# Two-layer transformer kernel: one step list per engine, layer norm on DVE, causal mask of layer 0 on TensorE

## The diff under test

Each engine (and the DMA queue) has a step list of its own. The two instructions that normalize (LNN) go from GpSimd to DVE, and the statistics have two buffers. The normalized tokens, the attention output and the rotary products no longer share a buffer with the attention sums. In layer 0 the causal mask of the transposed scores is added by two products on TensorE ahead of exp (STM), where GpSimd cleared them after exp; the mask products of MAX are a step of their own (MXM). The high and low parts of layer 0's output weights (wo0) and layer 1's query, key and value weights (qkv1) go from GpSimd to ACT and DVE. The load of the table follows that of the first indices.

```diff
-PIECES = [("qkv0", "act", "dve"), ("wo0", "pool", "pool"), ("qkv1", "pool", "pool"),
+PIECES = [("qkv0", "act", "dve"), ("wo0", "act", "dve"), ("qkv1", "act", "dve"),
           ("wo1", "act", "pool")] \
...
+ORDERS = {
...
+    "pe": """
+        X:0 QK:0 V:0 X:1 MAX:0:0 MAX:0:1 WARM:11 MXM:0:0 WARM:1 MXM:0:1 WARM:3 MAX:0:2 MXM:0:2 MAX:0:3 G:0:0 MXM:0:3
+        MAX:0:4 MXM:0:4 WARM:0 WARM:9 WARM:2 MAX:0:5 WARM:8 MXM:0:5 WARM:12 MAX:0:6 MXM:0:6 WARM:6 MAX:0:7 MXM:0:7
+        G:0:1 NM:0 QK:1 WARM:5 ST:0:0 STM:0:0 WARM:13 WARM:10 ST:0:1 ST:0:2 STM:0:1 WARM:7 STM:0:2 WARM:4 ST:0:3
+        STM:0:3 ST:0:4 PV:0:0 STM:0:4 ST:0:5 D:0:0 STM:0:5 PV:0:1 MAX:1:0 MXM:1:0 ST:0:6 STM:0:6 MAX:1:1 MXM:1:1
+        PV:0:2 MAX:1:2 MXM:1:2 ST:0:7 STM:0:7 G:0:2 PV:0:3 MAX:1:3 MXM:1:3 V:1 MAX:1:4 MXM:1:4 MAX:1:5 MXM:1:5
+        MAX:1:6 MXM:1:6 MAX:1:7 MXM:1:7 G:0:3 NM:1 TR:0 G:0:4 D:0:1 ST:1:0 STM:1:0 ST:1:1 STM:1:1 ST:1:2 STM:1:2
+        OT:0 G:0:5 PV:1:0 ST:1:3 ST:1:4 STM:1:3 D:0:2 STM:1:4 ST:1:5 PV:1:1 STM:1:5 PROJ:0 PV:1:2 ST:1:6 ST:1:7
...
+    "act": """
+        CAST:0 VALUE:0:0 X:0 HI:qkv0 VALUE:0:1 VALUE:0:2 VALUE:0:3 VALUE:0:4 VALUE:0:5 VALUE:0:6 QK:0 VALUE:0:7
+        CAST:1 V:0 X:1 VALUE:1:0 VALUE:1:1 VALUE:1:2 VALUE:1:3 VALUE:1:4 HI:wo0 WHI:0 VALUE:1:5 CAST:2 VALUE:1:6
...
+    "dve": """
+        LNS:0 DIFF BIT:0:0 LNN:0 BIT:0:1 BIT:0:2 X:0 BIT:0:3 LO:qkv0 SELECT:0:0 CONST LNS:1 SELECT:0:1 SELECT:0:2
+        SELECT:0:3 LNN:1 QK:0 SELECT:0:4 BIT:1:0 SELECT:0:5 SELECT:0:6 BIT:1:1 X:1 SELECT:1:0 BIT:1:2 SELECT:1:1
+        BIT:1:3 SELECT:1:2 MAX:0:0 MAX:0:1 MAX:0:2 SELECT:1:3 BIT:2:0 SELECT:1:4 MAX:0:3 SELECT:1:5 MAX:0:4
+        SELECT:1:6 MAX:0:5 BIT:2:1 MAX:0:6 MAX:0:7 G:0:0 BIT:2:2 SELECT:2:0 BIT:2:3 SELECT:2:1 BIT:3:0 SELECT:2:2
+        QK:1 SELECT:2:3 SELECT:2:4 SELECT:2:5 SELECT:2:6 BIT:3:1 BIT:3:2 SELECT:3:0 BIT:3:3 SELECT:3:1 MAX:1:0
+        SELECT:3:2 G:0:1 MAX:1:1 MAX:1:2 SELECT:3:3 SELECT:3:4 BIT:4:0 SELECT:3:5 MAX:1:3 SELECT:3:6 MAX:1:4 MAX:1:5
...
+    "pool": """
+        LNS:0 LNS:1 WLO:0 WLO:1 H:0:0 WLO:2 WLO:3 H:0:1 H:0:2 H:0:3 WLO:4 H:0:4 H:0:5 LNS:2 LO:gu1_0 LO:gu1_1 H:1:0
+        H:1:1 ROT:2 H:1:2 H:1:3 H:1:4 H:1:5 LO:dn1_1 LO:dn1_0 LO:gu1_2 LNS:3 H:2:0 H:2:1 LO:gu1_3 G:2:3 LO:gu1_4
+        H:2:2 LO:dn1_2 G:2:4 LO:gu1_6 LO:dn1_3 LO:gu1_5 G:2:5 G:2:6 ROT:3 G:2:7 ST:2:0 ST:2:1 ST:2:2 G:2:8 LO:dn1_4
...
-SCHEDULE = [step(token) for token in STEPS.split()]
-assert len(set(SCHEDULE)) == len(SCHEDULE)
-AT = {s: i for i, s in enumerate(SCHEDULE)}
-UNITS = {s: i for i, s in enumerate([s for s in SCHEDULE if s[0] in UNIT_KINDS])}
-
-
-def order_of(kind, ok=lambda s: True):
-    return {s[1]: i for i, s in enumerate([s for s in SCHEDULE if s[0] == kind and ok(s)])}
+ORDER = {engine: [step(token) for token in tokens.split()] for engine, tokens in ORDERS.items()}
+assert all(len(set(steps)) == len(steps) for steps in ORDER.values())
+
+
+def order_of(engine, kind, ok=lambda s: True):
+    return {s[1:] if s[2] is not None else s[1]: i
+            for i, s in enumerate([s for s in ORDER[engine] if s[0] == kind and ok(s)])}
+
+
+UNITS = {s: i for i, s in enumerate([s for s in ORDER["pe"] if s[0] in UNIT_KINDS])}
+
+
+def filled_by(s):
+
+    kind, r, j = s
+    if kind == "MAX":
+        return ("MXM", r, j)
+    if kind == "ST" and r < B:
+        return ("STM", r, j)
+    return s
+
+
+FILLED = [s for s in ORDER["pe"] if s in {filled_by(u) for u in UNITS}]
+FILL = {u: FILLED.index(filled_by(u)) for u in UNITS}
+AT_DVE = {s: i for i, s in enumerate(ORDER["dve"])}
...
+        xn = sb("xn", [P, BLK, D])
+        o_tok = sb("o_tok", [P, BLK, D])
...
-        xn = pvT[:, 2:4, :]
-        ropet = pvT[:, :, :]
-        o_tok = pvT[:, 0:2, :]
...
+        ROPET = (combB[:, 0:4, :], rawC[:, 1, 0:4 * S].rearrange("p (a s) -> p a s", a=4))
...
         def unit_filled(eng, s):
-            eng.wait_ge(unit_ready, UNITS[s] + 1)
+            eng.wait_ge(unit_ready, FILL[s] + 1)
...
-            for kind, r, j in SCHEDULE:
+            for kind, r, j in ORDER["pe"]:
...
+                elif kind == "MXM":
+
+                    if r == 0 and j == 0:
+                        pe.wait_ge(masks_set, 2)
                     for r2 in range(2):
-                        diag = banks(s)[:, r2, :].rearrange("p (a c) -> p a c", c=P)[:, 0:4:3, :]
-                        mm = pe.matmul(diag, identb[:, :], maskb[:, :, :], start=False, stop=True,
-                                       skip_group_check=True)
+                        diag = banks(("MAX", r, j))[:, r2, :].rearrange("p (a c) -> p a c", c=P)[:, 0:4:3, :]
+                        mm = pe.matmul(diag, identb[:, :], maskb[:, 0:1, :].broadcast_to([P, 2, P]), start=False,
+                                       stop=True, skip_group_check=True)
                     mm.then_inc(unit_ready, 1)
...
-                                           start=True, stop=True)
+                                           start=kb == 1, stop=r >= B, skip_group_check=True)
+                    if r >= B:
+                        mm.then_inc(unit_ready, 1)
+                elif kind == "STM":
+
+                    for r2 in range(2):
+                        diag = banks(("ST", r, j))[:, r2, P:3 * P].rearrange("p (a c) -> p a c", c=P)
+                        mm = pe.matmul(diag, identb[:, :], maskb[:, 1:2, :].broadcast_to([P, 2, P]), start=False,
+                                       stop=True, skip_group_check=True)
                     mm.then_inc(unit_ready, 1)
                 elif kind == "PV":
 
-                    pe.wait_ge(masked, NPAIR * r + 2 * j + 2)
+                    if j == 0:
+                        unit_read(pe, ("V" if r < B else "VR", r, None))
+                    if r < B:
+                        unit_read(pe, ("ST", r, 2 * j))
+                        unit_read(pe, ("ST", r, 2 * j + 1))
+                    else:
+                        pe.wait_ge(masked, NPAIR * (r - B) + 2 * j + 2)
...
-                    if B <= r + 1 < R and r + 1 != B:
-
-                        act.wait_ge(qk_lo, r + 1 - B + 1)
...
+                elif kind == "LNN":
+                    dve.wait_ge(ln_rstd, 2 * r + 2)
+                    if r >= 1:
+                        unit_filled(dve, ("X", r - 1, None))
+                    for blk in range(BLK):
+                        last = dve.tensor_scalar(xn[:, blk, :], xt[:, r % B, blk, :], mv[:, r % 2, blk, 0:1],
+                                                 rstd[:, r % 2, blk:blk + 1], ALU.subtract, ALU.mult)
+                    last.then_inc(xn_done, 1)
...
-                elif kind == "LNN":
-                    pool.wait_ge(ln_rstd, 2 * r + 2)
-                    if r >= 2:
-                        unit_filled(pool, ("TR", r - 2, None))
-                    if r == B:
-                        unit_filled(pool, ("TR", r - 1, None))
-                    if r >= 1:
-                        unit_filled(pool, ("X", r - 1, None))
-                    for blk in range(BLK):
-                        last = pool.tensor_scalar(xn[:, blk, :], xt[:, r % B, blk, :], mv[:, blk, 0:1], rstd[:, blk:blk + 1],
-                                                 ALU.subtract, ALU.mult)
-                    last.then_inc(xn_done, 1)
...
-        "mask_in": np.stack([mask, mask], axis=1).reshape(P, 2 * P), "esel_in": esel,
+        "mask_in": np.stack([mask, mask.T], axis=1).reshape(P, 2 * P), "esel_in": esel,
```

More of the change, by code:

```diff
@@ L80 @@
 FFN_BASE = [sum(NF[q // B] for q in range(r)) for r in range(R + 1)]
+CHUNK_LO_BY = ("pool", "pool", "pool", "pool", "pool")
 UNIT_KINDS = ("X", "NM", "QK", "TR", "V", "VR", "OT", "CT", "CB0", "CB1", "CB2", "MAX", "ST", "PROJ")
@@ L84 @@
 WARM_PRODUCTS = 8
[L93 to L123, removed]
@@ L148, in hidden_lo_by @@
     return "pool" if r < B or j < TS else "dve"
[L151 to L156, removed]
+CHUNK_LO_NTH = {e: order_of(e, "WLO") for e in ("dve", "pool")}
+HI_NTH = {e: order_of(e, "HI") for e in ("act", "pool")}
+LO_NTH = {e: order_of(e, "LO") for e in ("dve", "pool")}
+HID_NTH = {e: order_of(e, "H") for e in ("dve", "pool")}
 def build(nc, x_in, w0_lin, idx0, lut_in, w1_lin, rope_in, ident_in, mask_in, esel_in, iota_in, y_out):
@@ L225, in build @@
         xt = sb("xt", [P, B, BLK, D])
[L226 to L229, removed]
+        stats = sb("stats", [P, 2, BLK, 6])
+        mv = sb("mv", [P, 2, BLK, 2])
+        vareps = sb("vareps", [P, 2, BLK])
+        rstd = sb("rstd", [P, 2, BLK])
+        xn = sb("xn", [P, BLK, D])
+        o_tok = sb("o_tok", [P, BLK, D])
         xT = sb("xT", [P, B, 2, KT, S], F32R)
@@ L293, in build @@
         value_done, select_done = sem("value_done"), sem("select_done")
-        chunk_hi, chunk_lo = sem("chunk_hi"), sem("chunk_lo")
+        chunk_hi, chunk_lo = sem("chunk_hi"), {"dve": sem("dve_chunk_lo"), "pool": sem("pool_chunk_lo")}
         dve_passed, pool_passed, sp_passed = sem("dve_passed"), sem("pool_passed"), sem("sp_passed")
@@ L336, in chunk_ready @@
```

(102 more changed lines are left out.)

60 lines of the change are left out of this document (52 added, 8 removed).

## What the kernel has to compute

```python
x = L0_attn_x                                   # 16 x 256 x 256, float32
xn = _layernorm(x)
x = x + attn0(xn) + ffn0(xn)
xn = _layernorm(x)
x = x + attn1(xn) + ffn1(xn)

# attn0: 16 heads of 16, scale 1/16, causal softmax, projection
# ffn0:  weights are lut[idx] (16 entries); h = silu(gate) * up; 688 hidden rows
# attn1: 16 heads of 16, rotary embedding, scale 1/4, causal softmax, projection
# ffn1:  8 experts of 176 rows, the best 2 of each token weighted by their softmax share,
#        and a shared gated block of 352 rows
```

## Where the time went without the edit

| | before |
|---|---|
| device time, 3 runs | 250.90, 252.04, 254.84 us; median 252.04 us |
| profiled execution | span 249.2 us on its slowest core; the cores from 244.9 us |
| busy: PE, PEld | 208.9 us (84%), 174.6 us (70%) |
| busy: DVE, ACT, POOL | 171.7 us (69%), 140.8 us (56%), 135.7 us (54%) |
| chain by engine | PE 63%, DVE 13%, POOL 9%, issue 5%, DMA 4%, ACT 4% |

### Profiler output for the unedited kernel

The page is one execution under the profiler, slowest core; times in us unless marked ns, Lnnn a source line. Parts: engine busy times, 40 slices in busy tenths (PEclk is TensorE's granted clock), DMA queues, the critical chain, the costliest instruction groups (busy, mean ns, idle before and its releaser), DMA issues.

```text
span 249.2 us, 4644 instructions; the slowest of 8 cores (244.9 to 249.2 us)
## 1 busy us (share of the span) xinstructions
PE 208.9 (84%) x1710; PEld 174.6 (70%) x1710; DVE 171.7 (69%) x315; ACT 140.8 (56%) x234; POOL 135.7 (54%) x124
## 2 busy tenths in 40 slices
...
DMA packets 9957, 18.34 MB, mean 74 GB/s; under 512 B 2384, under 2 KB 3728, under 8 KB 9936
## 3 DMA queue, kind: packets, MB, share of 16 engines
q1 hardware_dynamic: 9936, 18.05, 29.4%
...
...
## 4 chain that ended last, share of the span: by engine, by line
PE 63%; DVE 13%; POOL 9%; issue 5%; DMA 4%; ACT 4%; SPq 1%; DVEq 0%; POOLq 0%; ACTq 0%
PE gu L453 7%; PE gu L454 7%; PE gu L455 7%; DVE values L750 6%; PE acc L453 5%; DMA rawB<-w_lin 4%; PE acc L454 4%; PE acc L455 4%; PE pv L552 3%; PE paira L516 3%; POOL pvT L937 3%; PE pairb L516 3%; POOL prob L952 2%; PE paira L521 2%; PE pairb L521 2%
## 5 line engine op out<-in xcount | busy, mean ns | idle before, releaser
L750 DVE COPY_PREDICATED values<-bits,values 128x1024 f32<-128x1024 uint16 (+2 forms) x35 | 47.2, 1350 | 1.2
L644 ACT ACTIVATE values<-bits,lut,lutd 128x1024 f32<-128x1024 uint16 (+2 forms) x40 | 41.8, 1094 | 2.0 <-DVE values L750 0.9
L717 ACT ACTIVATE th<-gu 128x256 f32<-128x256 f32 (+1 forms) x40 | 15.3, 382 | 43.5 <-PE gu L455 43.4
L920 POOL TENSOR_TENSOR hs<-hb,hs 128x256 fp32r<-128x256 f32 (+1 forms) x18 | 16.2, 905 | 33.8 <-ACT hs L726 33.8
L878 DVE SCALAR_TENSOR_TENSOR th<-th,gu 128x256 f32<-128x256 f32 (+1 forms) x40 | 16.7, 417 | 24.8 <-ACT th L717 24.6
L453 PE MATMUL gu<-xT,wG 128*128 128x256 f32 x112 | 32.9, 294 | 0.0
L960 POOL TENSOR_TENSOR hb<-hb,combB 128x256 f32<-128x256 f32 x22 | 16.9, 770 | 27.5 <-DVE hb L886 27.5
L454 PE MATMUL gu<-xT,wG 128*128 128x256 f32 x112 | 31.2, 279 | 0.0
L455 PE MATMUL gu<-xT,wG 128*128 128x256 f32 x112 | 31.2, 279 | 0.0
L952 POOL TENSOR_SCALAR_AFFINE_SELECT prob<-prob 128x512 f32<-128x512 f32 x32 | 27.4, 874 | 3.4 <-ACT prob L696 3.1
L726 ACT CAST hs<-hb 128x256 fp32r<-128x256 f32 (+1 forms) x40 | 15.7, 403 | 11.7 <-POOL hb L960 6.2
...
## 6 DMA issues: line engine op xcount, KB each, us to landing
...
```

The costliest lines, as they stand in the source:

```text
L644: act.activation(value_of(r, j), bit_of(r, 0), ACT.Identity, scale=lutd[:, j:j + 1], bias=lut[:, 2 * j:2 * j + 1]).then_inc(value_done, 1)
L750: dve.copy_predicated(value_of(r, kept), bit_of(r, bit), value_of(r, other)).then_inc(select_done, 1)
L920: pool.tensor_tensor(hs[rows, g % 3, 1, :], hb[rows, g % 2, :], hs[rows, g % 3, 0, :].bitcast(F32), ALU.subtract).then_inc(h_lo["pool"], 1)
```

## Forecast, written ahead of the run

TensorE's own products bound layer 1; in layer 0 it waits and DVE is busiest. Moves 1.7 + 0.7 + 2.4 + 1.5 - 3.5, about 3 us, plus 5 us from lists give 244 us, range 235 to 253 us.

## Timing with the edit

Faster: a run takes 7.5% less time than it did.

The kernel after takes 232.25 us (231.55 to 233.23, 4 runs) beside 251.55 us before on the same chip: a ratio of 0.9247, 95% interval 0.921 to 0.9284, so 19.3 us less by the medians (18.9 by the ratio). The range of the prediction began at 235 us. Slow executions, in which the cores of one die took over 1% longer than those of the other at a lower granted clock, are left out of the ratios, and of the time with the normalization back on GpSimd (two of its four).

A forecast was written before the change was run, and what follows sets the result against it.

The forecast's parts named there:

- 3 us from the work taken off GpSimd: Layer 0, seam and start: moves off GpSimd save 1.7, 0.7, 2.4 and 1.5 us, less 3.5 us charged; about 3 us.
- 5 us from the lists: Layer 0: with lists of their own engines wait less for one another; 5 us allowed from shorter TensorE gaps.
- GpSimd stands in the chain of layer 0 and its selection costs 2.4 us there: Layer 0: without its 16 causal selections on GpSimd, 2.4 us of waiting in one place of the chain go.
- taking work away from GpSimd gives back 1.5 us at the low half of the decoded weights: Low half of the last decoded weights, 1.80 us in the chain behind other GpSimd work: 1.5 us saved.
- DVE takes on 5 us and passes 1.5 us on: DVE takes on some 5 us of moved work, of which 1.5 us is charged to the time.
- The strongest way to slower: DVE, nearly full in layer 0, passes on its extra 5 us and mask products stand in the chain: about 258 us.
- the 3.5 us: Charges subtracted from the moves' savings: 2 us for mask products on TensorE and 1.5 us for DVE's extra work.
- the seam gives 1.7 us, and the start 0.7 us: Normalization on DVE saves 1.7 us at the seam to layer 1; a 0.69 us subtraction leaves the start.
- mask products cost 2 us of TensorE: Layer 0: 16 more pairs of mask products take some 9 us on TensorE, most filling gaps; 2 us charged.
- a gain can only come from layer 0 and the seam: Layer 1 is bound by TensorE's own products, 29.4 of 30 us busy, and the change removes none there.

## Afterwards

### Why the prediction was wrong: the parts were added, and each needs the other

The prediction said 244 us, as 3 us from the work taken off GpSimd and 5 us from the lists. The kernel took 232.25 us where 251.55 us was the time before. The direction was right; the gain forecast, 8 us, was less than half of the 19.3 us measured.

**The main cause.** The step that failed is the sum: the two parts were added, with no term for what each would run into without the other, and that term was 9.0 us (8.6 by the ratios), nearly half of the gain. Each part alone came out near its own. With the new lists and the old placement the kernel took 245.59 us, 5.4 us less than before; with the new placement in the old common order 246.14 us, 4.9 us less. Together they gain 19.3 us. (Both single runs keep the separate buffers and the table's load behind that of the first indices, so what these bring by themselves is in both numbers; it was not measured. Other lists, made for the old placement, were not tried.)

They meet in the stretch from the product that turns the row maxima of sequence 0 to the first transposes of layer 1: 64.6 us before, 66.9 with the lists alone, 61.2 with the moves alone, 55.6 with both. The two single changes sum to 1.1 us there, both together give 9.0. The traces show what each ran into. With the lists alone, a weight piece was still on GpSimd, two of DVE's predicated copies beside it took 3.97 and 3.62 us instead of 0.94, and TensorE waited 2.7 and 2.2 us for the row maxima behind them, and 3.2 us more for selected probabilities. With the moves alone, the low half of that weight piece, now 1.78 us of DVE, stood in the old order right ahead of row maxima for which TensorE waited 3.9 us; behind that wait its granted clock was 0.58 to 0.70 for 10 us, by core. The kernel with both makes this low half at 95.22 us, behind the maxima. Which other steps of the lists bring the rest of that stretch, and the 5.7 us ahead of it that are there with the lists whatever the placement (51.6 to 45.9 us), was not separated.

**That GpSimd stands in the chain of layer 0 and its selection costs 2.4 us there.** Right in kind, too small for the final kernel. With the selection put back on GpSimd there, it took 241.12 us, 8.9 us more, net of the mask products that this run does not make. Selections on a spare buffer that nobody reads, at 13 of the 16 places, with at least as much GpSimd time (114.7 us busy; 109.8 us with the real ones), cost 1.0 us, inside the intervals. So it is mainly the wait, not the load; the load of the last three selections alone was not tried. The prediction took one place in one chain; with the chain made shorter elsewhere, the selection, queued on GpSimd behind other work, ends several waits (4.1 us on the slowest core). More of it is TensorE's clock: in a stretch of 17 us around the longest of these waits, 2.4 us, the slowest core was granted 0.60 of the clock and ended at 239.3 us; another core had the same wait, kept 1.00 and ended at 231.5 us. What decides between them was not found. In the kernel before, TensorE was idle for 40.3 us of the slowest core's span and its mean clock was 0.903; after, 32.0 us and 0.956.

**That taking work away from GpSimd gives back 1.5 us at the low half of the decoded weights.** The two weight pieces that leave GpSimd as well had no term of their own, and that was the largest omission. With the two pieces back on GpSimd the final kernel took 240.58 us, 8.3 us more. Their two long instructions of 4.24 and 3.45 us ran beside two of DVE's predicated copies, which took 3.88 and 4.27 us where one takes 1.00 us alone: 6.2 us on DVE, ahead of a result for which TensorE then waited 5.5 us. (In that run the load of the second piece was issued earlier too; what that does by itself was not tried.) The trace of the kernel before had the sign: a copy of 3.14 us, where others of its shape took 0.95 us, beside the 3.48 us of that piece. The Trainium skill has this on the page "SBUF — State Buffer", section "Who interferes with whom": a DVE instruction with two inputs in SBUF contends with a GpSimd instruction that reads SBUF, and the later one waits for the whole of the other. The copies read the bits and the values from SBUF, and each started just behind its GpSimd instruction (0.34 and 0.05 us). The second agrees: it ended 0.87 us behind GpSimd's instruction, about the time of a copy alone. The first ended together with it, so it did not wait for the whole and then take its own 1.00 us.

**That DVE takes on 5 us and passes 1.5 us on.** The load was right, its effect wrong in sign for the final kernel. DVE received the normalization (eight instructions of 0.41 us) and three low halves where it had one (1.8 and 0.7 us more), 5.8 us in sum. Its busy time fell all the same, from 171.7 to 162.2 us: 35 copies fell from 47.2 to 42.1 us with less running beside them on GpSimd, and the rest is spread over other instructions. That DVE passes work on is seen in the old order, with the 1.78 us named above. The strongest way to slower, given as 258 us, did not come about; that sum is also too high by itself, as 244 us and the full 5 and 9 us charge the 3.5 us that were already in it twice (254.5 us without).

**That the seam gives 1.7 us, and the start 0.7 us.** The pair of normalizing instructions takes 0.74 us on DVE and 2.44 us on GpSimd, 1.7 us as said. Put back alone it cost about 1.9 us (233.83 and 234.53 us). That is near the term, but not where it was said to be: layer 1's first transposes came only 0.2 us later, and 2.9 us were lost behind them. At the start, the 0.69 us subtraction left the chain as said: it now runs at 12.00 us, while ACT still casts the first weights (11.97 to 13.43 us). What that alone is worth was not measured.

**That mask products cost 2 us of TensorE.** The 32 products were busy 3.0 us on one bank pair and 3.5 us on the other, 6.5 us where 9 was estimated; TensorE's busy time fell all the same, from 208.9 to 199.5 us, while its mean clock rose from 0.903 to 0.956. What they cost by themselves was not measured.

**That a gain can only come from layer 0 and the seam.** Not quite. From 160 to 190 us, in layer 1, TensorE is busy 29.3 of 30 us, as before (29.4). But from layer 1's first transposes to the end the median core gained 4.2 us of its 18.8, 2.2 of them in the last stretch (46.9 to 44.7 us), where the lists alone gave 2.0. So the 5.4 us of the lists alone met their term of 5 us partly by luck: 5.9 us came ahead of the product that turns the first maxima and 2.0 in the last stretch of layer 1, and 2.3 were lost between, where layer 0's gaps were to shorten.

The three moves put back one at a time cost 8.9, 8.3 and about 1.9 us, 19.1 us in sum; all three together cost 13.3 us. The first two overlap: each holds up the stretch ahead of layer 1's first transposes, to 61.1 and 61.9 us from 55.6.
